# State-space products of a fusion kernel, shared between VectorE and GpSimd

## The chip, the cores and the metric

One Trainium2 chip. The kernel runs on all 8 cores at once, two batch entries a core, with no exchange between cores. The metric is the device time of the slowest core in microseconds (us).

## The reference, cut to what matters

For each of 256 tokens h, 64 complex states n and 256 time steps l, an image kernel is made from the drawn parameters, then text tokens are appended, and an attention block and a mixture of experts follow:

```python
dt = exp(log_dt);  A = -exp(inv_A_real) + 1j * A_imag
dA = (1 + A * dt / 2) / (1 - A * dt / 2)            # (256, 64)
V  = exp(log(dA)[:, :, None] * arange(256))         # dA ** l
K  = 2 * einsum('chn,hnl->chl', C * B, V).real      # (16, 256, 256)
h  = concatenate([K, txt], axis=1)                  # (16, 384, 256)
h  = h + attention(layernorm(h));  h = h + experts(layernorm(h))
```

A change of the order of these sums is inside the rounding of float32. Everything here is float32; the later products split their operands into a high and a low part.

## The kernel before, in words

The 256 tokens lie as 128 channels x two halves; the 64 states of the one half are partitions 0 to 63, those of the other 64 to 127. A time step l is written 16 a + w. V (VR and VI, real and imaginary, 128 channels x 16) holds the powers dA^w for w = 0 to 15, G (GR and GI, 128 channels x 16 steps x 2 batches) holds 2 C B dA^(16 a). TensorE sums over the states: for each channel it multiplies ZR by GR and ZI by GI, where ZR and ZI are V's halves laid beside zeros, ZI with a minus sign.

Everything up to the token blocks is in one block of five hand-ordered queues.
- SP loads the parameters and all weights.
- VectorE (from L330) makes dt, then dA in VR[:, :, 1] and VI[:, :, 1] (L358, L359), powers 2 to 15 by `squared` and `by_power` (L383 to L399), the step factors dA^16, 32, 64, 128 in step_r and step_i by `squared`, and G by doubling with `times` (L367 to L380), six instructions for a complex product: four multiplications, a subtraction, an addition. The first four steps of G are made for all channels, the other twelve in four chunks of 40, 40, 32 and 16 channels, each ending with a mark (L468). Then come the sine turns (L429 to L441), the low part of the query and key weights (L207), and two transposes that bring kps from PSUM into image (L477).
- GpSimd zeroes ZR and has one small power (L485) for the scalar factors.
- ScalarE zeroes ZI, scales two weights (L299), copies the high parts, places V in ZR and ZI (L310) and makes the sine table (L317).
- TensorE waits for each mark and makes the chunk's products (L497) into kps, for each channel two, of 32 x 32.

The end of the block holds all engines together. Then each engine runs its own hand-written list of steps (PE_STEPS, ACT_STEPS, DVE_STEPS, POOL_STEPS, SP_STEPS; first the norm of batch 0: `ln10.0`, `pos0.0`, then `xT`, `q`, `k`, `v`, the attention rounds `s` and `st`, the experts `F` and `Down`). A step waits on semaphores for what it reads. `pos` is xn at L781; `xT` on VectorE is L855; GpSimd's `wl0.0` makes the low part of the other small weights (L207); its `hb` is L971, its expert products' low parts L945. image is laid out as time step, then batch (512 per half), so a token of one batch is read with a stride.

Of the kernel before, what the change touches and what calls it, by code (L numbers as in the profile page):

```python
# [11 lines left out]
P = 128  # L12
CORES = 8
BATCH, HID, NST = 16 // CORES, 256, 64
TXT = 128
D = 256
# [13 lines left out]
CHUNK_SIZE = (40, 40, 32, 16)  # L30
CHUNK_FROM = (0, 40, 80, 112)
# [30 lines left out]
def spelled(text):  # L62
# [46 lines left out]
    ln10.0 pos0.0 xT0.0 xT1.0 ln10.1 q0.0 k0.0 pos0.1 q1.0 k1.0 v0.0 xT0.1 s0.0 s1.0 s2.0 xT1.1 s3.0 s4.0 s5.0 q0.1  # L109
# [42 lines left out]
def fusion_kernel(nc, ssm, c_ri, log_dt, txt, rby, qk_bias, rows, freq, w_up, w_down, w_small, ident_c, out):  # L152
# [4 lines left out]
    with ctx:  # L157
# [33 lines left out]
        image = sb("image", [P, HALVES, POW * AHEAD * BATCH])  # L191
# [12 lines left out]
        def low_part(eng, flat, lo, hi):  # L204
# [7 lines left out]
        inv_exp, dve_step, base_ready = (  # L212
            sem(n) for n in ("inv_exp", "dve_step", "base_ready"))
        powers_whole, chunk_whole = sem("powers_whole"), sem("chunk_whole")
        zeros_set, powers_placed = sem("zeros_set"), sem("powers_placed")
        hi_small, small_scaled = sem("hi_small"), sem("small_scaled")
        k_full, root_in, root_done, scal_ready = (
            sem(n) for n in ("k_full", "root_in", "root_done", "scal_ready"))
# [4 lines left out]
        with tok:  # L223
# [6 lines left out]
            step_r, step_i = (sb(name, [P, LEVELS, P], f32, tok) for name in ("step_r", "step_i"))  # L230
            VR, VI = sb("VR", [P, P, POW], f32, tok), sb("VI", [P, P, POW], f32, tok)
# [4 lines left out]
            kps = ps("kps", [P, GROUP * HALVES * POW], tok)  # L236

            V, G, CC = (VR, VI), (GR, GI), (C[:, 0], C[:, 1])
            base = tuple(par[:, n, :] for n in (3, 4))
            steps_of = [(step_r[:, n, :], step_i[:, n, :]) for n in range(LEVELS)]  # L240


            CHUNKS = [(first, count) for first, count in zip(CHUNK_FROM, CHUNK_SIZE)]
# [8 lines left out]
            def ahead(lo, hi, first=0, count=P):  # L252

                return tuple(part[:, first:first + count, lo:hi, :].rearrange("p j a b -> p j (a b)") for part in G)

            def stride(level, lanes, first=0, count=P):

                return tuple(part[:, first:first + count].unsqueeze(2).to_broadcast([P, count, lanes])
                             for part in steps_of[level])
# [9 lines left out]
            with nc.Block() as block:  # L269
# [16 lines left out]
                def _(act):  # L286
                    act.dma_start(par[NST:P, 0, :], log_dt[P:2 * P].partition_broadcast(NST)).then_inc(dt_in, 16)
# [6 lines left out]
                    act.activation(par[:, 1, :], par[:, 1, :], ACT.Exp).then_inc(inv_exp, 1)  # L294
                    act.wait_ge(small_in, 16)
                    act.wait_ge(scal_ready, 1)
# [8 lines left out]
                    act.wait_ge(zeros_set, 2)  # L305
                    act.wait_ge(powers_whole, 1)
                    for z, v, sign in ((ZR, VR, 1.0), (ZI, VI, -1.0)):
                        for half in range(HALVES):
                            rows_h = slice(half * NST, (half + 1) * NST)
                            act.activation(z[rows_h, :, half, :], v[rows_h], ACT.Copy, scale=sign) \  # L310
                                .then_inc(powers_placed, 1)
# [9 lines left out]
                def _(dve):  # L321
# [39 lines left out]
                    free_at = [0, 0]  # L361

# [5 lines left out]
                    def times(o, a, m):  # L368

                        turn = len(free_at) % 2  # L370
                        x, y = room(X[:, turn], o[0]), room(Y[:, turn], o[1])
                        dve.wait_ge(dve_step, count[0])
                        counted(dve.tensor_tensor(o[0], a[0], m[0], ALU.mult))
                        cross_x = counted(dve.tensor_tensor(x, a[1], m[1], ALU.mult))
                        counted(dve.tensor_tensor(o[1], a[0], m[1], ALU.mult))
                        cross_y = counted(dve.tensor_tensor(y, a[1], m[0], ALU.mult))
                        dve.wait_ge(dve_step, cross_x)
                        counted(dve.tensor_tensor(o[0], o[0], x, ALU.subtract))
                        dve.wait_ge(dve_step, cross_y)
                        free_at.append(counted(dve.tensor_tensor(o[1], o[1], y, ALU.add)))  # L380

                    def squared(o, a):

                        turn = len(free_at) % 2
                        x = room(X[:, turn], o[0])
                        dve.wait_ge(dve_step, count[0])
# [3 lines left out]
                        dve.wait_ge(dve_step, cross_x)  # L390
                        free_at.append(counted(dve.tensor_tensor(o[0], o[0], x, ALU.subtract)))
# [4 lines left out]
                    def by_power(n, count):  # L396

                        times(powers(V, n + 1, n + count + 1), powers(V, 1, count + 1), wide(power(n), count))

                    def factors():  # L400

                        red, blue, yel = (scal[:, 5 + n:6 + n] for n in range(3))
                        tmp = t[:, 0, :]
                        dve.wait_ge(scal_in, 16)
                        dve.wait_ge(rby_in, 32)
                        step(dve.tensor_scalar(tmp[:, 3:4], red, TENSION * DK, float(DK), ALU.mult, ALU.add))
                        dve.tensor_scalar(scal[:, C_EPS:C_EPS + 1], blue, 0.1 * LN_EPS, LN_EPS, ALU.mult, ALU.add) \
# [822 lines left out]
```

## Time and profile before

| | us |
|---|---|
| median of 3 runs (257.79 to 258.47) | 258.38 |
| the profiled execution | 257.45 |
| its span, slowest core (of 251.9 to 255.7) | 255.7 |
| VectorE busy | 176.7 |
| TensorE busy | 178.7 |
| ScalarE busy | 128.6 |
| GpSimd busy | 88.5 |

All times below are of that slowest core. In a timeline row stand the start, the duration, the engine (PE TensorE, PEld its weight load, DVE VectorE, ACT ScalarE, POOL GpSimd), the line, the operation, written tile <- read tiles, and its shape; `xN` says that the row stands for N in a row; in square brackets is idle time before it and what ended it. In the first 60 us TensorE is busy for no more than the state-space products.

### The profile page before, as it was taken

How to read it: one execution, taken by the hardware profiler on the slowest of the kernel's cores; microseconds unless marked ns; L12 is line 12 of the kernel's file. 1: busy time of each engine (PE TensorE's matmuls, PEld its weight loads, DVE VectorE, ACT ScalarE, POOL GpSimd, SP SyncE). 2: the span in 40 equal slices, each digit the busy share in tenths (PEclk: the TensorE clock that was granted, in tenths of full speed). 3: DMA queues.
4: the chain of work that ended last, by engine and by line, in shares of the span. 5: the costliest groups of instructions: out<-in, count | busy, mean ns of one | idle time of the engine just before them, and what ended most of it. 6: DMA issues, size and time to landing. Idle time of an engine off the chain costs nothing.

```text
span 255.7 us, 4557 instructions; the slowest of 8 cores (251.9 to 255.7 us)
## 1 busy us (share of the span) xinstructions
PE 178.7 (70%) x1689; PEld 137.2 (54%) x1689; DVE 176.7 (69%) x424; ACT 128.6 (50%) x191; POOL 88.5 (35%) x90
## 2 busy tenths in 40 slices
PE   0000000333279998899889998896999999999993
PEld 0000000332259575344333633496998999999993
DVE  2999999999979889999998395425765431322321
ACT  5200089700255964576677778742345754444440
POOL 5000000000099951655551011033554454444441
PEclk9999999999999999999999999999799999999999
DMA  3999400000003508000000000016213022331101
GB/s 93 243 338 339 151 0 0 3 3 3 3 1 145 224 4 338 35 2 4 3 6 2 4 0 0 1 31 212 75 62 112 14 106 85 123 122 65 63 0 62
DMA packets 8181, 19.65 MB, mean 77 GB/s; under 512 B 1152, under 2 KB 4960, under 8 KB 7776
## 3 DMA queue, kind: packets, MB, share of 16 engines
q1 hardware_dynamic: 7648, 18.81, 21.6%
q10 hardware_dynamic: 512, 0.56, 1.0%
q8 instruction: 13, 0.21, 0.3%
q14 instruction: 8, 0.07, 0.1%
HBM read 13.72 MB, written 0.84 MB: 57 GB/s over the span
## 4 chain that ended last, share of the span: by engine, by line
PE 51%; DVE 9%; ACT 4%; DMA 3%; POOL 2%; issue 2%; DVEq 0%; ACTq 0%
PE ring L1055 8%; PE ring L999 7%; PE ring L1000 7%; PE ring L1001 6%; PE av_ps L1072 5%; ACT probs L715 3%; PE side L999 3%; DVE m_neg L876 3%; PE side L1000 3%; PE side L1001 3%; DMA gates<-gate_dram 2%; PE av_ps L1000 2%; PE av_ps L1001 2%; PE av_ps L999 2%; DMA gate_dram<-gate_t 1%
## 5 line engine op out<-in xcount | busy, mean ns | idle before, releaser
L945 POOL TENSOR_TENSOR act_l<-gated,act_h 128x384 fp32r<-128x384 f32 x36 | 36.9, 1027 | 55.1 <-ACT act_h L668 55.0
L764 DVE TENSOR_TENSOR gated<-gated,gates 128x384 f32<-128x384 f32 x32 | 19.7, 618 | 40.6 <-ACT gated L657 35.1
L497 PE MATMUL kps<-ZR,GR 128*32 128x32 f32 x256 | 7.3, 242 | 57.8 <-DVE mark L468 57.8
L876 DVE TENSOR_REDUCE m_neg<-ring 128x2 f32<-128x768 f32 x48 | 44.3, 952 | 3.5 <-PE ring L1055 2.5
L715 ACT ACTIVATE probs<-ring 128x768 f32<-128x768 f32 x48 | 37.9, 809 | 15.0 <-PE ring L1055 11.1
L497 PEld LDWEIGHTS kps<-ZR,GR 128*32 128x32 f32 x256 | 6.8, 155 | 58.2 <-issue 48.1
L1055 PE MATMUL ring<-QK 64*128 64x384 f32 x192 | 33.9, 408 | 4.5 <-ACT probs L715 2.5
L999 PE MATMUL ring<-dn_h,act_h 128*128 128x256 f32 x108 | 31.1, 288 | 2.1 <-POOL act_l L945 2.1
L1055 PEld LDWEIGHTS ring<-QK 64*128 64x128 f32 x192 | 16.3, 184 | 28.6 <-issue 12.7
L668 ACT ACTIVATE act_h<-gated 128x384 fp32r<-128x384 f32 x36 | 18.8, 523 | 25.3 <-DVE gated L764 24.0
L1000 PE MATMUL ring<-dn_l,act_h 128*128 128x256 f32 x108 | 30.8, 285 | 0.0
L1001 PE MATMUL ring<-dn_h,act_l 128*128 128x256 f32 x108 | 30.7, 284 | 0.0
L999 PEld LDWEIGHTS ring<-dn_h,act_h 128*128 128x128 f32 x108 | 20.7, 192 | 2.5 <-ACT act_h L668 2.4
L1072 PE MATMUL av_ps<-probs,v_aug 128*32 128x384 f32 x192 | 20.5, 498 | 0.8 <-ACT probs L715 0.7
L1001 PEld LDWEIGHTS ring<-dn_h,act_l 128*128 128x128 f32 x108 | 20.9, 193 | 0.0
L1000 PEld LDWEIGHTS ring<-dn_l,act_h 128*128 128x128 f32 x108 | 20.8, 193 | 0.0
L957 POOL MEMSET QK<- 128x1536 f32 x4 | 5.5, 1386 | 37.7 <-DVE eps_attn L843 37.7
L207 POOL TENSOR_TENSOR dn_l<-dn_raw,dn_h 128x512 fp32r<-128x512 f32 x9 | 11.3, 1274 | 11.0 <-DVE m_split L886 11.0
L207 POOL TENSOR_TENSOR up_l<-up_raw,up_h 128x512 fp32r<-128x512 f32 x9 | 11.3, 1276 | 8.7 <-DVE m_split L886 8.7
L299 ACT ACTIVATE ws_raw<-ws_raw,scal 128x512 f32<-128x512 f32 x2 | 1.3, 714 | 25.2 <-DVE qkb L421 25.2
L657 ACT ACTIVATE gated<-side 128x384 f32<-128x384 f32 x18 | 8.8, 491 | 10.0 <-PE side L1001 9.8
L657 ACT ACTIVATE gated<-av_ps 128x384 f32<-128x384 f32 x18 | 8.8, 490 | 7.6 <-PE av_ps L1001 7.5
(209 smaller groups left out, 445.1 us busy)
## 6 DMA issues: line engine op xcount, KB each, us to landing
gates<-gate_dram SPq DMA_DIRECT2D x16, 384.0 KB, 3.5
up_raw<-in_w_up SPq DMA_DIRECT2D x1, 2304.0 KB, 17.9
dn_raw<-in_w_down SPq DMA_DIRECT2D x1, 2304.0 KB, 23.7
QK<-qk_h SPq DMA_DIRECT2D x8, 192.0 KB, 2.4
QK<-qk_h SPq DMA_DIRECT2D x4, 384.0 KB, 2.7
QK<-qk_l SPq DMA_DIRECT2D x8, 192.0 KB, 2.4
ws_raw<-in_w_small SPq DMA_DIRECT2D x1, 1040.0 KB, 11.3
out<-h SPq DMA_DIRECT2D x2, 384.0 KB, 2.5
```

Source lines behind the costliest of these rows:

```text
L207: return eng.tensor_tensor(l, raw, h.bitcast(f32), ALU.subtract)
L657: act.activation(gated[:, u % 3, :], up_ps[u % 2][:, 0:TOK], ACT.Gelu).then_inc(gelu_done, 1)
L668: act.activation(act_h[:, u % 3, :], gated[:, u % 3, :], ACT.Copy).then_inc(hi_done, 1)
L715: read(act.activation(probs[:, r % NP], psum(what, n, b).rearrange("p (e n) -> p e n", e=2)[:, :, 0:TOK], ACT.Exp), what, n, b, 2)
L764: dve.tensor_tensor(gated[:, u % 3, :], gated[:, u % 3, :], gates[at % GATE_RING][:, q % 2, :], ALU.mult) \
L876: read(dve.tensor_reduce(m_neg[b][:, n // NT // PART, n % NT, :, n // NT % PART], psum(what, n, b).rearrange("p (e n) -> p e n", e=2)[:, : ...
L945: pool.tensor_tensor(act_l[:, u % 3, :], gated[:, u % 3, :], act_h[:, u % 3, :].bitcast(f32), ALU.subtract).then_inc(lo_done, 1)
L999: pe.matmul(to, a[0], w[0], start=first, stop=False, **more)
L1000: pe.matmul(to, a[0], w[1], start=False, stop=False, **more)
L1001: return pe.matmul(to, a[1], w[0], start=False, stop=last, **more)
L1055: ins = pe.matmul(psum(what, n, b)[:, e * BANK:e * BANK + TOK], left[rows_e], right[rows_e, p, :], start=True, stop=True)
L1072: ins = pe.matmul(av_ps[32 * j:32 * j + 32, 0:TOK], v_aug[b][:, i, 4 * g + j, :], probs[:, (r + j // 2) % NP, j % 2, :], start=i == 0, sto ...
```

## The change

GpSimd makes G for channels 84 to 127 from 2 C B on, in SBUF, in chunks of 28 and 16 channels for steps 4 to 15. VectorE makes it for channels 0 to 83, in chunks of 24, 36 and 24 channels. For VectorE's channels copies of the step factors lie in PSUM (`held`), and the cross products too (`cross`). Their steps 8 to 15 aren't summed: G times dA^128 is left as four products, two in G and two in V's place, and TensorE adds two matmuls a channel (16 steps' columns halved) to sum them. V may be overwritten once ScalarE has placed it, which now happens in two parts, powers 0 to 8 and 9 to 15. The powers and the scalar factors are issued in another order, with waits on single instructions by number in place of a wait after each. ScalarE makes the sine turns' first step. The low part of the query and key weights moves from the block to a step `wql0.0` behind `pos0.0`. kps has its two sides exchanged and image becomes dense for each batch, so the norm and the `h` sums read it in order.

```diff
-CHUNK_SIZE = (40, 40, 32, 16)
+APART = AHEAD // 2
+OWN = 84
+DVE_CHUNKS = ((0, 24), (24, 36), (60, 24))
+POOL_CHUNKS = ((84, 28), (112, 16))
+PE_CHUNKS = ((0, "DVE", DVE_CHUNKS[0]), (0, "POOL", POOL_CHUNKS[0]), (1, "DVE", DVE_CHUNKS[1]),
+             (2, "DVE", DVE_CHUNKS[2]), (1, "POOL", POOL_CHUNKS[1]))
...
-    ln10.0 pos0.0 xT0.0 xT1.0
+    ln10.0 pos0.0 wql0.0 xT0.0 xT1.0
...
-        image = sb("image", [P, HALVES, POW * AHEAD * BATCH])
+        image = sb("image", [P, BATCH, HALVES, D])
...
+            held = ps("held", [P, 2, BANK], tok)
+            cross = ps("cross", [P, 3 * BANK], tok)
...
+                    act.wait_ge(zeros_set, 2)
+                    act.wait_ge(powers_low, 1)
+                    place(0, POW // 2 + 1)
+                    act.wait_ge(scal_ready, 1)
+                    act.wait_ge(cst_in, 32)
+                    act.activation(turns[:, :, 0, :], frq[:, :, :], ACT.Identity, scale=scal[:, C_FREQ:C_FREQ + 1])
+                    act.activation(turns[:, :, 1, :], frq[:, :, :], ACT.Identity, scale=scal[:, C_FREQ:C_FREQ + 1],
+                                   bias=quarter[:, :]).then_inc(angle, 1)
...
                     act.wait_ge(powers_whole, 1)
+                    place(POW // 2 + 1, POW)
...
+                    def own_times(o, a, m):
+                        x, y = (room(cross[:, n * BANK:(n + 1) * BANK], part) for n, part in enumerate(o))
+                        after(count[0])
+                        after(products(o, a, m, x, y))
+                        sums(o, x, y)
+                    def own_apart(first, size):
...
+                        dve.wait_ge(dve_step, count[0])
+                        counted(dve.tensor_tensor(real, gr, sr, ALU.mult))
+                        counted(dve.tensor_tensor(imag, gr, si, ALU.mult))
+                        counted(dve.tensor_tensor(real_2, gi,
+                                                  own_steps(LEVELS, APART * BATCH, first, size)[1], ALU.mult))
+                        own_whole.append(counted(dve.tensor_tensor(imag_2, gi, sr, ALU.mult)))
...
+                    crossed = square_products(power(2), power(1), aside(0))
+                    at_root.append(first_factors())
+                    after(crossed)
+                    z2 = square_difference(power(2), aside(0))
...
+                    third = products(power(3), power(1), power(2), aside(2), aside(3))
...
+                    fifth = products(five, powers(V, 1, 4), wide(power(4), 3), five_x, five_y)
...
+                    for part, z in zip(held_eighth, power(8)):
+                        counted(dve.tensor_scalar(part, z, 1.0, None, ALU.mult))
...
+                    dve.memset(mark[:, :], 0.0).then_inc(powers_low, 1)
...
+                    at_steps.append(counted(dve.tensor_scalar(held_steps[0][:, 3], step_r[:, 3, 0:OWN], 1.0, None,
+                                                              ALU.mult)))
+                    nine = powers(V, 9, POW)
+                    nine_x, nine_y = (room(z, nine[0]) for z in (kps, cross))
+                    after(products(nine, powers(V, 1, POW - 8), wide(held_eighth, POW - 9), nine_x, nine_y))
+                    after(sums(nine, nine_x, nine_y))
+                    dve.memset(mark[:, :], 0.0).then_inc(powers_whole, 1)
+                    own_times(ahead(0, 1, 0, OWN), (C[:, 0, 0:OWN], C[:, 1, 0:OWN]),
+                              [part.unsqueeze(2).to_broadcast([P, OWN, BATCH]) for part in held_base])
+                    own_times(ahead(1, 2, 0, OWN), ahead(0, 1, 0, OWN), own_steps(0, BATCH, 0, OWN))
+                    own_times(ahead(2, 4, 0, OWN), ahead(0, 2, 0, OWN), own_steps(1, 2 * BATCH, 0, OWN))
+                    for n, (first, size) in enumerate(DVE_CHUNKS):
+                        own_times(ahead(4, 8, first, size), ahead(0, 4, first, size),
+                                  own_steps(2, 4 * BATCH, first, size))
+                        if n == 0:
+                            dve.wait_ge(powers_placed, 4 * HALVES)
+                        own_apart(first, size)
                     whole_turns()
                     part_turns()
-                    dve.wait_ge(hi_small, 1)
-                    low_part(dve, ws_flat, 0, 2 * WMAT)
...
+                    pool.wait_ge(dve_step, at_steps[0])
+                    times(ahead(0, 1, OWN, others), (C[:, 0, OWN:P], C[:, 1, OWN:P]),
+                          [par[:, n, OWN:P].unsqueeze(2).to_broadcast([P, others, BATCH]) for n in (3, 4)])
+                    times(ahead(1, 2, OWN, others), ahead(0, 1, OWN, others), other_steps(0, BATCH, OWN, others))
+                    times(ahead(2, 4, OWN, others), ahead(0, 2, OWN, others), other_steps(1, 2 * BATCH, OWN, others))
+                    for first, size in POOL_CHUNKS:
+                        times(ahead(4, 8, first, size), ahead(0, 4, first, size), other_steps(2, 4 * BATCH, first, size))
+                        times(ahead(8, 16, first, size), ahead(0, 8, first, size), other_steps(3, 8 * BATCH, first, size))
+                        at_pool.append(done[0])
...
-                            for left, right in ((GR, ZR), (GI, ZI)):
+                            for left, right, lane in ((ZR, GR, 0), (ZR, VR, APART), (ZI, VI, APART), (ZI, GI, 0)):
+                                if lane and whose == "POOL":
+                                    continue
...
+                    elif what == "wql":
+                        low_part(dve, ws_flat, 0, 2 * WMAT).then_inc(qk_split, 1)
...
+                        pe.wait_ge(qk_split, 1)
```

## Rows read from the trace of the kernel before

**Rows 1.** Busy time of each engine in a stretch (x instructions), clock, DMA share.
```profile
27.10:64.40 37.30, 6.66 (x448) 6.29 (x448) 36.51 (x100) 16.12 (x9) 0.56 (x1) 1.00 0.04 13
```

**Rows 2.** Waits: engine, tile and line, releaser, us in total, times, longest.
```profile
PE kps L497 <- DVE mark L468: 57.8, 4, 48.2
```

**Rows 3.** Timeline of VectorE, first powers and factors.
```profile
13.00 0.38 DVE L387 TENSOR_TENSOR VR<-VR 128x128 f32<-128x128 f32 x1
...
18.13 0.71 DVE L375 TENSOR_TENSOR VI<-VR,VI 128x512 f32<-128x512 f32 x1
...
22.92 1.08 DVE L375 TENSOR_TENSOR VI<-VR,VI 128x896 f32<-128x896 f32 x1
...
28.51 0.28 DVE L388 TENSOR_TENSOR X<-step_i 128x128 f32<-128x128 f32 x1
...
31.57 0.14 DVE L409 TENSOR_SCALAR scal<-scal 128x1 f32<-128x1 f32 x1
```

**Rows 4.** Timeline of VectorE, end of the first chunk and start of the second.
```profile
46.34 0.82 DVE L378 TENSOR_TENSOR GR<-GR,X 128x640 f32<-128x640 f32 x1
47.07 0.82 DVE L380 TENSOR_TENSOR GI<-GI,Y 128x640 f32<-128x640 f32 x1
47.93 0.49 DVE L373 TENSOR_TENSOR GR<-GR,step_r 128x320 f32<-128x320 f32 x1
```

**Rows 5.** Timeline of VectorE from the last mark into the norm.
```profile
64.38 0.06 DVE L468 MEMSET mark<- 128x1 f32 x1
...
65.60 0.56 DVE L435 TENSOR_SCALAR X<-X 128x768 f32<-128x768 f32 x1
66.20 0.96 DVE L441 SCALAR_TENSOR_TENSOR X<-X 128x768 f32<-128x768 f32 x1
67.07 1.22 DVE L207 TENSOR_TENSOR ws_l<-ws_raw,ws_h 128x1024 fp32r<-128x1024 f32 x1
68.21 1.31 DVE L477 STREAM_TRANSPOSE image<-kps 128x512 f32<-128x512 f32 x2
69.85 0.17 DVE L843 COPY eps_attn<-scal 128x3 f32<-128x3 f32 x1 [0.34 <-PEq L269]
```

**Rows 6.** Timeline of TensorE: first chunk's first and last of 20 rows; last row.
```profile
48.16 0.33 PE L497 MATMUL kps<-ZR,GR 128*32 128x32 f32 x8 [48.16 <-DVE mark L468]
...
50.18 0.34 PE L497 MATMUL kps<-ZI,GI 128*32 128x32 f32 x8
...
65.27 0.32 PE L497 MATMUL kps<-ZI,GI 128*32 128x32 f32 x8
```

**Rows 7.** GpSimd's products by form: busy us, mean ns, idle before.
```profile
L207 POOL TENSOR_TENSOR dn_l<-dn_raw,dn_h 128x512 fp32r<-128x512 f32 x9 | 11.3, 1274 | 11.0 <-DVE m_split L886 11.0
...
L971 POOL TENSOR_TENSOR h<-image,row_b 128x256 f32<-128x256 f32 x4 | 3.4, 858 | 0.0
...
L971 POOL TENSOR_TENSOR h<-text,row_b 128x256 f32<-128x256 f32 x2 | 1.5, 730 | 0.0
```

**Rows 8.** Timeline of ScalarE: two of its four placements of V.
```profile
36.39 3.82 ACT L310 ACTIVATE ZR<-VR 64x2048 f32<-64x2048 f32 x2
```

**Rows 9.** Timeline of all engines in the first norm.
```profile
73.48 1.28 DVE L781 SCALAR_TENSOR_TENSOR xn<-xn,rstd,pe_tab 128x256 f32<-128x256 f32 x3 [0.59 <-POOL rstd L940]
...
74.84 2.59 POOL L207 TENSOR_TENSOR ws_l<-ws_raw,ws_h 128x512 fp32r<-128x512 f32 x2
...
75.40 0.49 ACT L689 ACTIVATE xT_h<-side 128x384 fp32r<-128x384 f32 x1 [2.75 <-PE side L1093]
...
75.92 0.56 DVE L855 TENSOR_TENSOR xT_l<-side,xT_h 128x384 fp32r<-128x384 f32 x1 [1.16 <-ACT xT_h L689]
```

**Rows 10.** gated in the experts: its duration ns min/median/max; one beside GpSimd.
```profile
L764 DVE TENSOR_TENSOR gated<-gated,gates x32: 536/559/1089, 175.6 to 248.1; 128x384 f32<-128x384 f32 x32
...
238.94 1.02 POOL L945 TENSOR_TENSOR act_l<-gated,act_h 128x384 fp32r<-128x384 f32 x1 [1.41 <-ACT act_h L668]
239.57 0.80 DVE L764 TENSOR_TENSOR gated<-gated,gates 128x384 f32<-128x384 f32 x1 [1.57 <-ACT gated L657]
```

More of the change, by code:

```diff
@@ L286, in _, with place @@
                 def _(act):
+                    def place(lo, hi):
+                        for z, v, sign in ((ZR, VR, 1.0), (ZI, VI, -1.0)):
+                            for half in range(HALVES):
+                                rows_h = slice(half * NST, (half + 1) * NST)
+                                act.activation(z[rows_h, :, half, lo:hi], v[rows_h, :, lo:hi], ACT.Copy, scale=sign) \
+                                    .then_inc(powers_placed, 1)
                     act.dma_start(par[NST:P, 0, :], log_dt[P:2 * P].partition_broadcast(NST)).then_inc(dt_in, 16)
@@ new lines, in _ @@
+                    after(crossed)
+                    z4 = square_difference(power(4), aside(1))
+                    after(third)
+                    third = sums(power(3), aside(2), aside(3))
+                    after(z4)
+                    crossed = square_products(power(8), power(4), aside(0))
+                    third_factors()
+                    after(third)
+                    five = powers(V, 5, 8)
+                    five_x, five_y = (room(z[:, 1], five[0]) for z in (X, Y))
@@ new lines, in _ @@
+                    dve.wait_ge(bc_in, 32)
+                    counted(dve.tensor_scalar(par[:, 3:5, OWN:P], par[:, 3:5, OWN:P], 2.0, None, ALU.mult))
+                    after(crossed)
+                    z32 = square_difference(steps_of[1], aside(2))
+                    for part, n in zip(held_base, (3, 4)):
+                        counted(dve.tensor_scalar(part, par[:, n, 0:OWN], 2.0, None, ALU.mult))
+                    after(z32)
+                    crossed = square_products(steps_of[2], steps_of[1], aside(3))
@@ new lines, in _ @@
+                    dve.tensor_scalar(qkb[:, :, 0], qkb[:, :, 0], scal[:, C_LOGIT:C_LOGIT + 1], None, ALU.mult) \
+                        .then_inc(scal_ready, 1)
+                    after(crossed)
+                    z64 = square_difference(steps_of[2], aside(3))
+                    for part, z in zip(held_steps, (step_r, step_i)):
+                        counted(dve.tensor_scalar(part[:, 0:2], z[:, 0:2, 0:OWN], 1.0, None, ALU.mult))
+                    after(z64)
+                    crossed = square_products(steps_of[3], steps_of[2], aside(0))
@@ new lines, in _ @@
+                    for part, z in zip(held_steps, (step_r, step_i)):
+                        counted(dve.tensor_scalar(part[:, 2], z[:, 2, 0:OWN], 1.0, None, ALU.mult))
+                    after(crossed + 1)
+                    z128 = square_difference(steps_of[3], aside(0))
+                    for level, factor in ((3, 1.0), (LEVELS, -1.0)):
+                        counted(dve.tensor_scalar(held_steps[1][:, level], step_i[:, 3, 0:OWN], factor, None, ALU.mult))
+                    after(z128)
@@ L480, in _, with counted @@
+                    for b in range(BATCH):
+                        dve.transpose(image[:, b].rearrange("p h (a w) -> p a h w", w=POW),
+                                      kps[:, :].rearrange("p (h w a b) -> p b a h w", h=HALVES, w=POW, b=BATCH)[:, b])
                 @block.gpsimd
                 def _(pool):
+                    done = [0]
+                    def counted(ins):
+                        done[0] += 1
+                        ins.then_inc(pool_step, 1)
+                        return done[0]
```

226 lines of the change are left out of this document (113 added, 113 removed).

## The prediction

> **What bounds the kernel now.** I read the waits first, then the stretches, then the order of instructions on each engine. Up to 69.8 us the kernel builds the state-space part, and there VectorE is the bound: it is busy 36.5 of the 37.3 us from 27.1 to 64.4, while GpSimd has one instruction in that stretch [rows 1]. TensorE spends 57.8 us waiting for VectorE's four marks [rows 2]; its own share of a chunk is short. The last products end at 64.38, and then VectorE still has the sine turns and the low part of the query and key weights before the two transposes start at 68.21. The rest of the kernel begins at 69.85 [rows 5]. TensorE's last products start before 65.3 and last 0.3 us [rows 6], so these transposes wait for VectorE's own queue and not for TensorE. What the change gains or loses in this part moves everything behind it, unless something new becomes late there.
>
> **Prices.** Independent VectorE instructions on 640 elements start 0.73 us apart, though each lasts 0.82; one that waits for its predecessor starts 0.86 after it, so a wait costs 0.13 [rows 4]. On 128 dense elements one lasts 0.28, so by the same overlap of 0.08 it costs 0.20. Between the two sizes lies 0.07 us plus 1.04 ns an element; 512 elements in V (0.61) and 896 (1.00) fit it, after the overlap. 128 elements at V's stride last 0.38 and cost 0.28; a one-element instruction costs about 0.07 [rows 3]. GpSimd takes 0.730 us for 256 elements and 1.274 for 512: 0.18 us plus 2.13 ns an element, which I round to 0.165 plus 2.17 ns; its strided form of 256 takes 0.858 [rows 7].
>
> **VectorE up to the step factors.** It starts from VI's first power at about 13.0 [rows 3]. The new order issues powers 2, 4, 3, 8, 5 to 7, then the steps 16 to 128, with other work placed where a result has to land. 21 instructions on 128 strided elements at 0.28 are 5.9 us. Six for powers 5 to 7 (384 elements, 0.47 each by the formula) are 2.9 with their short runs. 13 on 128 dense elements are 2.6. Ten of the factors' small ones are 0.7, the two larger scalings 0.5, five memsets 0.4. Twelve copies and scalings for PSUM and for GpSimd's channels are 2.3: two strided ones at 0.28, the others of 84 to 168 elements at 0.16 to 0.25. Some six waits that nothing fills are 0.6. Sum 15.9: VectorE issues the last at 28.9, and GpSimd may start at 29.1.
>
> **VectorE after that.** Powers 9 to 15: six of 896 elements at 1.00 and two waits, 6.3, to 35.2. The three wide products for 84 channels: 168, 168 and 336 elements, six instructions each and two waits of 0.13, so 1.7, 1.7 and 2.8, to 41.4. Chunk of 24 channels: six of 192 elements at 0.27 plus 0.26, then four unsummed ones of 384 at 0.47 plus a wait, 3.9, to 45.3. Chunk of 36: 2.5 plus 2.8, to 50.6. Last chunk 3.9, to 54.5. Today this point is 64.38 [rows 5]: VectorE is 9.9 us earlier, as it gives away 44 of 128 channels and the summing of the upper eight steps.
>
> **GpSimd.** Seven products of six instructions on 88, 88, 176, 224, 448, 128 and 256 elements: 42 x 0.165 = 6.9, and 8448 elements x 2.17 ns = 18.3, together 25.2. From 29.1 it ends at 54.3, next to VectorE. Its bounds: if the waits overlap as the neighbours in its rows do, about 1 us less; if its slices of G and its repeated step factors cost what the strided form costs, (0.858 - 0.165) / 256 = 2.7 ns an element, it takes 29.7 and ends at 58.8. I take the dense price, as most of its slices are runs of 4 to 16 elements or whole temporaries.
>
> **Do they disturb each other?** This trace shows both cases. gated has two inputs in SBUF and lasts 0.536 to 0.559 when undisturbed; started at 239.57 in the middle of a GpSimd product that ended at 239.96 it lasted 0.80, that is, it ended 0.41 behind GpSimd's end [rows 10]. So two SBUF inputs wait for GpSimd. But xT_l reads one operand in PSUM, ran inside GpSimd's ws_l (74.84 to 77.43), and lasted 0.56 for the same 384 elements [rows 9]. The change gives every VectorE instruction between 29 and 54.5 just this form, so I take no stretch, for either engine. The sine turns do meet GpSimd's last instruction perhaps; they run from 54.5 to 56.0 (0.56 and 0.96 [rows 5]) while VectorE would wait for TensorE anyway, so even a wait of 0.7 is covered.
>
> **The price of PSUM.** xT_l, with a PSUM input, costs no more than gated without one (0.56 against 0.559 [rows 9, 10]), so the sum has nothing for it. No row shows VectorE writing products to PSUM; I bound that from below by nothing, and from above by the 0.08 that a strided operand adds to 128 elements (0.28 against 0.20 [rows 3]). 54 instructions touch PSUM behind the step factors (6 for the powers, 36 in six summed products, 12 unsummed), so up to 4.3 us. I take zero, since the row with a PSUM input is the nearest. The Trainium skill speaks against the change here: "VectorE: DVE Perf Modes", section on the TRN2 errata, gives a vector instruction a fixed 58 cycles with its source in SBUF and 120 with its source in PSUM, and at 0.96 GHz 54 instructions would be an estimated 3.5 us slower by it. The 0.56 us row does not agree with that.
>
> **TensorE.** 40 channels take from 48.16 to about 50.3, so a channel's two products cost 53 ns [rows 6]. VectorE's channels now have four, two of them with half the columns: at most 107 ns, at least 80; I take the upper. The second VectorE chunk (36 channels, 3.9) starts at 50.7 and ends at 54.5, just in time. The last one, 24 channels, is 2.6: 57.1. Then GpSimd's last 16 at 53 ns, 0.85, and 0.2 to the end: 58.1. With cheap half-width products 57.6. So the transposes now wait for TensorE, at 58.1 in place of 68.21: 10.1 us earlier. GpSimd's end may slip by 2.8 us (54.3 to 57.1) without a cost.
>
> **ScalarE.** Four placements took 7.7, of which one pair is 3.82 [rows 8]. The first nine powers are 9/16, 4.3, from 24 to 28.3. Two turns are about 0.5 each (an activation of 384 took 0.49 [rows 9]); the rest of its nine instructions before the turn to the sine is under 16.1 - 7.7 = 8.4 [rows 1, 8], weights' high copy of dn included, though that stays behind the placements. So the powers 9 to 15 are placed by 41.2 at the latest; VectorE needs that before it overwrites V at about 43.3. ScalarE is covered with 2 us to spare.
>
> **The moved low part.** 1.22 us leave VectorE's path before the transposes (within the 10.1). It now follows pos0.0, that is, the three xn instructions that end at 74.76. VectorE idled 1.16 us there, waiting for xT_h [rows 9]. 1.22 against 1.16 costs 0.1. GpSimd's own ws_l, two SBUF inputs like it, starts at 74.84, and VectorE can issue some 0.15 before that; GpSimd then starts 1.1 late, which its memsets absorb. The dense image shortens two xn and GpSimd's four h instructions; rstd from GpSimd ends later than those xn do, so that pays nothing.
>
> **Sum.** 10.1 less 0.1 is 10.0 us. The profiled execution took 257.45 (span 255.7, 1.75 around it), so 247.45; it lay 0.93 under the median of 258.38, and against that median the forecast is 248.4.
>
> **The rivals.**
> A, GpSimd is late: the strided price, end at 58.8. TensorE's last 16 channels then start there, 59.9, so 1.8 later: 250.2. For it: short runs and broadcast operands that no row has, and an exact balance on paper. Against it: 2.8 us of slack.
> B, PSUM costs: 4.3 us on VectorE's chain by the upper bound, 252.7. For it: no row of a write. Against it: xT_l.
> C, ws_l collides: GpSimd gets in first, as its memset ends only 0.1 behind VectorE's xn. VectorE then waits one GpSimd instruction of 1.3 and xT_l comes 1.3 late: 249.7.
> D, the other side: also the instructions with one operand in PSUM shut out GpSimd, or the reverse, so the two queues run one after the other from 29.1. VectorE's 25.4 and GpSimd's 25.2 then end at 79.7, TensorE some 1.1 later, 12.6 later than 68.21: 271. It decides from 10 us of mutual stretch on. xT_l undisturbed inside ws_l speaks against it, and ws_l too kept its length.
> That the change doesn't do what it says: the transposes come earlier, but the next part is late for another reason, such as the loads. SP has everything long before; I see nothing for this.
>
> **How the numbers follow.** Forecast 0.55, A 0.2, B 0.1, C 0.1, D with its like 0.04, gain fully lost 0.01. Only D is slower. 0.3% (0.8 us) is about what a measurement here can tell from no change, and the cases other than D lie far beyond it. The range starts at 246.5 (half-width products cheap, 0.5; VectorE's unfilled waits, 0.6 and twelve of 0.13, mostly at nothing, 1.4) and reaches over A and C to B's 252.7.
>
> **What would show it.** Right: VectorE issues its last step copy near 29; its products in 35 to 54 keep 0.07 us plus 1.04 ns an element; GpSimd is busy without gaps from 29 to 54 with 224 elements at 0.65 us; the transposes wait for TensorE and start near 58. Wrong: VectorE instructions in that stretch that end with GpSimd's (D); a fixed 0.06 to 0.08 more on each (B); GpSimd ending behind 57 with TensorE idle before its last chunk (A); the low part of 2.5 us instead of 1.2 (C).

## The result, and the profile after

The changed kernel takes 256.0 us (median of 5 runs, 255.26 to 256.7) against 258.38 (257.79 to 258.68): a ratio of 0.9911, interval 0.9885 to 0.9938. That is 2.3 us faster, where 10 were forecast and 246.5 was the low and 252.7 the high end of the range. Of the profiled run the slowest core is core 0 (254.4 us); its rows follow. All ratios are of fast executions; two executions of the kernel before beside x1_sum and x5_order, 275.39 and 271.81 us with a granted clock of 0.86 to 0.87 on cores of one die, are left out.

VectorE and GpSimd did what the sum said, and a little more. In VectorE's timeline (start, duration) the last copy of a step factor, a product of the first chunk, the last product, and the transposes:

```profile
27.97 0.23 DVE L556 TENSOR_SCALAR held<-step_r 128x84 f32<-128x84 f32 x1
...
41.03 0.35 DVE L407 TENSOR_TENSOR GI<-GR,held 128x192 f32<-128x192 f32 x1
41.29 0.35 DVE L408 TENSOR_TENSOR cross<-GI,held 128x192 f32<-128x192 f32 x1
...
52.86 0.55 DVE L492 TENSOR_TENSOR VI<-GI,held 128x384 f32<-128x384 f32 x1
...
66.10 1.31 DVE L578 STREAM_TRANSPOSE image<-kps 128x512 f32<-128x512 f32 x2 [11.24 <-PE kps L632]
```

VectorE's last product ends at 53.4, 11 us before the mark of [rows 5], and then it waits 11.24 us for TensorE. GpSimd's timeline, one multiplication, one addition and its last instruction:

```profile
41.49 0.95 POOL L597 TENSOR_TENSOR Y<-GI,step_r 128x448 f32<-128x448 f32 x1
42.40 1.14 POOL L599 TENSOR_TENSOR GR<-GR,Y 128x448 f32<-128x448 f32 x1
...
50.13 0.73 POOL L601 TENSOR_TENSOR GI<-GI,Y 128x256 f32<-128x256 f32 x1
```

It is done at 50.9. So both had finished by 53.4, while TensorE's last products start at 65.7 and end at 66.0. These are all the rows of TensorE's timeline in that stretch that name idle time ahead of them:

```profile
44.50 0.34 PE L632 MATMUL kps<-GR,ZR 128*32 128x32 f32 x8 [44.50 <-DVE VI L492]
...
49.33 0.27 PE L632 MATMUL kps<-GI,ZI 128*32 128x32 f32 x2 [1.62 <-issue]
...
53.05 0.24 PE L632 MATMUL kps<-VR,ZR 128*32 128x16 f32 x2 [1.81 <-issue]
...
56.78 0.24 PE L632 MATMUL kps<-VR,ZR 128*32 128x16 f32 x2 [1.81 <-issue]
...
60.51 0.24 PE L632 MATMUL kps<-VR,ZR 128*32 128x16 f32 x2 [1.80 <-issue]
...
64.24 0.24 PE L632 MATMUL kps<-VR,ZR 128*32 128x16 f32 x2 [1.80 <-issue]
```

Five stops of 1.6 to 1.8 us, and "issue" says that nothing in the profile ended them: no semaphore, no other engine. They are 3.73 us apart on this core, from the first to the last. Counting the x of all rows between them, they stand ahead of matmul instruction 220, 348, 476, 604 and 732 of 848 (each product in float32 is two such instructions, each with its weight load). Two of the intervals, in the view by stretches, show what is constant:

```profile
53.05:56.78 3.73, 1.92 (x128) 1.80 (x128) 1.78 (x3) 0.89 (x1) 0.00 (x0) 1.00 0.02 4
56.78:60.51 3.73, 1.93 (x128) 1.81 (x129) 0.00 (x0) 0.00 (x0) 0.00 (x0) 1.00 0.02 4
```

Each holds 128 matmul instructions and 128 loads, 256 instructions, done in 1.92 us, whether VectorE works beside them or not. The clock column says 1.00, but this core's records of the clock begin only at 76.8 us, with a rise. Core 2 has records for the same stretch, and its stops end at 48.26, 51.98, 55.44 and 59.17:

```profile
48.26:51.98 3.72, 1.44 (x128) 1.30 (x128) 3.62 (x11) 0.00 (x0) 2.11 (x4) 1.00 0.02 4
55.44:59.17 3.73, 1.92 (x129) 1.80 (x129) 0.00 (x0) 0.00 (x0) 0.00 (x0) 0.50 0.02 4
```

With a granted clock of 1.00 (2.4 GHz) 128 instructions are done in 1.44 us and the stop behind them lasts 2.29; with 0.50 (1.2 GHz) they take 1.92, as on core 0, and the stop lasts 1.81. So core 0 was at the lower level, and the period is 3.7 us at both: the clock does not set it. The 4 GB/s over 3.73 us (the last column) are about 16 KB, 64 bytes for each of the 256. The DMA view of 28 to 67 us has those transfers, 6 packets of 0.10 MB together:

```profile
q8 instruction: 6, 0.10, 1.1%
```

**Theory S**, formed from this: TensorE waits for its own instructions. They come in blocks of 256, a block every 3.7 us, and a burst of short products uses one up in 1.9. Theory P is that VectorE's and TensorE's traffic in PSUM slows TensorE, theory T that the narrow tiles or the use of V do.

### The profile page after: what moved, and what is told of

Its sections match the earlier page's. It is cut to its first block, busy times and chain, and to the rows that moved or that the text cites. A ratio compares the mean times of both kernels' runs of the same rounds, so it can differ in the third digit from the quotient of the medians.

```text
span 254.4 us, 5278 instructions; the slowest of 8 cores (250.9 to 254.4 us)
## 1 busy us (share of the span) xinstructions
PE 184.0 (72%) x2025; PEld 142.0 (56%) x2025; DVE 164.4 (65%) x422; ACT 131.0 (51%) x197; POOL 111.2 (44%) x132
## 4 chain that ended last, share of the span: by engine, by line
PE 48%; DVE 11%; ACT 4%; DMA 3%; issue 3%; POOL 3%; DVEq 0%; ACTq 0%
PE ring L1184 8%; PE ring L1128 6%; PE ring L1129 6%; PE ring L1130 6%; PE av_ps L1201 5%; DVE m_neg L1006 3%; ACT probs L845 3%; PE side L1128 3%; PE side L1129 3%; PE side L1130 3%; DMA gates<-gate_dram 2%; PE av_ps L1129 2%; PE av_ps L1130 2%; PE av_ps L1128 2%; DVE h L966 1%
## 5 line engine op out<-in xcount | busy, mean ns | idle before, releaser
L632 PE MATMUL kps<-GR,ZR 128*32 128x32 f32 x256 | 10.6, 241 | 44.5 <-DVE VI L492 44.5
L632 PEld LDWEIGHTS kps<-GR,ZR 128*32 128x32 f32 x256 | 8.6, 156 | 44.5 <-issue 44.5
L216 POOL TENSOR_TENSOR dn_l<-dn_raw,dn_h 128x512 fp32r<-128x512 f32 x9 | 11.3, 1282 | 10.9 <-DVE m_split L1016 10.9
L216 POOL TENSOR_TENSOR up_l<-up_raw,up_h 128x512 fp32r<-128x512 f32 x9 | 11.3, 1278 | 9.0 <-DVE m_split L1016 9.0
L632 PE MATMUL kps<-VR,ZR 128*32 128x16 f32 x168 | 8.2, 215 | 7.2 <-issue 7.2
L315 ACT ACTIVATE ZR<-VR 64x1152 f32<-64x1152 f32 (+1 forms) x4 | 4.5, 1116 | 16.8 <-DVE mark L529 16.0
## 6 DMA issues: line engine op xcount, KB each, us to landing
ws_raw<-in_w_small SPq DMA_DIRECT2D x1, 1040.0 KB, 10.9
```

The source lines that it names most:

```text
L216: return eng.tensor_tensor(l, raw, h.bitcast(f32), ALU.subtract)
L632: ins = pe.matmul(to, left[:, c].rearrange("p h w -> p (h w)"), right[:, c] if lane else right[:, c].rearrange("p a b -> p (a b)"), start= ...
```

## The experiments

In all of them "pairs" are matmul instructions with their loads. Start of the transposes is given as the mean over the 8 cores of the profiled run: 67.9 before, 65.5 in the change.

**x1_sum**, VectorE sums the upper eight steps again. 512 pairs in place of 848. The cross products' regions in PSUM are laid one and a half banks apart in place of one, as they are larger; x5_order and all that build on x1_sum or x5_order have this too.

```diff
-                        x, y = (room(cross[:, n * BANK:(n + 1) * BANK], part) for n, part in enumerate(o))
+                        x, y = (room(cross[:, n * 3 * BANK // 2:(n + 1) * 3 * BANK // 2], part) for n, part in enumerate(o))
...
-                        if n == 0:
-                            dve.wait_ge(powers_placed, 4 * HALVES)
-                        own_apart(first, size)
+                        own_times(ahead(8, 16, first, size), ahead(0, 8, first, size),
+                                  own_steps(3, 8 * BATCH, first, size))
+                        at_own.append(count[0])
...
-                                if lane and whose == "POOL":
+                                if lane:
```

> The upper eight steps are summed by VectorE again (six instructions a chunk in place of four), so TensorE has 512 matmul instructions in place of 848; the sharing with GpSimd and the operands in PSUM stay. Theory S (the supply of TensorE's instructions, 128 pairs every 3.7 us, is what it waits for): VectorE's products end 3.6 us later, near 57, no gap of 1.8 us stands behind that, the transposes start at 58.5 to 60, and the kernel takes 249 to 251 us. Rival P (VectorE's and TensorE's traffic in PSUM slows TensorE): the gaps stay, about one for each 128 instructions, transposes near 64. Rival T (VectorE reads and writes of V, or the narrow tiles): as S for the gaps, since V is no longer read.

Measured 249.4 us, ratio 0.9682 (0.9658 to 0.9706). VectorE's turns start at 57.37, the transposes at 59.8. More work on VectorE and less on TensorE gave 6 us over the change. Gaps did not quite go: on the slowest core two are left (1.65 and 0.70 us), ahead of pairs 348 and 476.

**x2_skip**, the change without TensorE's two added matmuls a channel: the upper eight steps of 84 channels keep one of four products.

```diff
-                                if lane and whose == "POOL":
+                                if lane:
```

> Left out: TensorE's two added matmuls a channel, so the upper eight steps of 84 channels keep one of their four products. VectorE works as in the change. Theory S: no gaps once VectorE is done; the transposes start within 3.5 us of its last product at 53.3, at 55.5 to 57, about 9 us earlier than in the changed kernel. Rival P: gaps of 1.8 us stay while VectorE or ScalarE are active, so a start of 58 or later.

Measured 246.97 us in one run. The transposes start at 56.8 to 58.0 on the eight cores, so 8 us of the change's nearly 13 between VectorE's last product and the transposes are these matmuls. I had the transposes at 55.5 to 57, and my "no gaps" was wrong: on the slowest core stops of 2.28 and 1.38 us stand ahead of pairs 348 and 476, the first while VectorE works, the second with VectorE idle.

**x3_more**, the kernel before with 848 pairs: the two products of channels 0 to 83 done twice, so their sums are doubled.

```diff
-                            for left, right in ((GR, ZR), (GI, ZI)):
+                            for left, right, again in ((GR, ZR, 0), (GR, ZR, 1), (GI, ZI, 1), (GI, ZI, 0)):
+                                if again and four >= 84:
+                                    continue
...
-                                                    start=left is GR, stop=left is GI)
+                                                    start=left is GR and not again, stop=left is GI and not again,
+                                                    skip_group_check=True)
```

> The kernel before, with each of the two matmuls of channels 0 to 83 done twice (these channels' sums are doubled), so 848 matmul instructions; no operand in PSUM on VectorE, no narrow tile, V not read. Theory S: TensorE gets gaps of 1.8 us between bursts of 128, and ends 18 us behind the first burst of some 220, near 69 to 70; the transposes start 1 to 2 us later than 68.2. Rivals P and T: no gap inside a chunk, each chunk of 40 lasts 4.3 us in one piece, the transposes stay at 68.2.

Measured 258.82 us in one run, transposes at 68.7. TensorE's rows of its slowest core that have idle time ahead of them:

```profile
47.74 0.44 PE L499 MATMUL kps<-ZR,GR 128*32 128x32 f32 x16 [47.74 <-DVE mark L468]
...
52.01 0.22 PE L499 MATMUL kps<-ZI,GI 128*32 128x32 f32 x2 [1.22 <-issue]
...
54.72 0.44 PE L499 MATMUL kps<-ZR,GR 128*32 128x32 f32 x16 [1.65 <-DVE mark L468]
...
58.92 0.27 PE L499 MATMUL kps<-ZI,GI 128*32 128x32 f32 x2 [1.52 <-issue]
...
62.37 0.27 PE L499 MATMUL kps<-ZI,GI 128*32 128x32 f32 x2 [1.52 <-issue]
...
66.10 0.27 PE L499 MATMUL kps<-ZI,GI 128*32 128x32 f32 x2 [1.79 <-issue]
```

The stops came as S says, ahead of pairs 220, 476, 604 and 732, in a kernel that has no operand of VectorE in PSUM, no narrow tile and no read of V. P and T fall. At pair 348 there was none on this core, since TensorE had just waited for a mark; on six of the others there was a short one, of 0.1 to 0.85 us. I had put the end 1.3 us too late, and the transposes moved 0.8 us in place of 1 to 2: time in which TensorE waits for data still brings in a block.

**x4_alt**, the change with its added matmuls reading the upper half of G in place of V, so two of the upper steps' products count twice and two not at all.

```diff
-((ZR, GR, 0), (ZR, VR, APART), (ZI, VI, APART), (ZI, GI, 0))
+((ZR, GR, 0), (ZR, GR, APART), (ZI, GI, APART), (ZI, GI, 0))
...
-                                                    right[:, c] if lane else right[:, c].rearrange("p a b -> p (a b)"),
+                                                    right[:, c, lane:].rearrange("p a b -> p (a b)") if lane else right[:, c].rearrange("p a b -> p (a b)"),
...
```

> The changed kernel, its two added matmuls reading the upper half of G in place of V (so two of the four products of the upper steps are taken twice and two left out): the same number, sizes and places. Theory S: nothing changes, gaps of 1.8 us, transposes at 65 to 66. Rival T, the part that blames V: the gaps go, transposes before 60.

Measured 256.46 us in one run, transposes at 65.7; on the slowest core five stops of 1.35 to 2.08 us ahead of the same five pairs. Whether the added matmuls read V or G does not matter.

**x5_order**, x1_sum with GpSimd's second chunk ahead of VectorE's third in TensorE's order.

```diff
-    (2, "DVE", DVE_CHUNKS[2]),
     (1, "POOL", POOL_CHUNKS[1]),
+    (2, "DVE", DVE_CHUNKS[2]),
```

> As x1_sum, but TensorE takes GpSimd's second chunk ahead of VectorE's third. Theory S: behind VectorE's last product only 96 instructions are left in place of 160, fewer than the 128 of one supply, so the last gap (0.70 us) goes and 0.85 us of work with it: transposes 1.5 to 1.8 us earlier than in x1_sum, at 59.1 to 59.4, and the kernel 247.7 to 248.2 us. Rival (TensorE's chunks are bound by their products' speed): 0.85 us, 248.6.

Measured 249.73 us, ratio 0.9654 (0.9595 to 0.9713); transposes at 60.3, no earlier than in x1_sum. Both the forecast (59.1 to 59.4, kernel 247.7 to 248.2) and the rival missed. TensorE's rows with idle time on the slowest core:

```profile
44.96 0.34 PE L632 MATMUL kps<-GR,ZR 128*32 128x32 f32 x8 [44.96 <-DVE GI L413]
...
51.55 0.34 PE L632 MATMUL kps<-GR,ZR 128*32 128x32 f32 x8 [3.59 <-DVE GI L413]
...
55.31 0.27 PE L632 MATMUL kps<-GI,ZI 128*32 128x32 f32 x2 [1.62 <-issue]
...
59.04 0.27 PE L632 MATMUL kps<-GI,ZI 128*32 128x32 f32 x2 [1.53 <-issue]
```

The number left after the last product is not what counts. Pair 208 ended at 48, and TensorE then waited for data until 51.55 with 12 pairs to go to a border of its blocks. The border at 220 was crossed at 51.7, the block behind 348 was there 3.6 us later, at 55.31, and the one behind 476 again 3.73 later, at 59.04. So a block seems to be asked for only when the block directly ahead of it is begun. (The expectation of y1_pad below says "two ahead", but its times are worked out with one.) The same core's DMA shows it. Each of these blocks is a transfer of 16 KB on the instruction queue, and 164 GB/s over a tenth of a microsecond is the start of one:

```profile
46.70:46.80 0.10, 0.10 (x24) 0.10 (x19) 0.10 (x1) 0.00 (x0) 0.10 (x1) 1.00 0.60 164
46.80:52.60 5.80, 2.21 (x165) 2.07 (x161) 5.70 (x12) 0.00 (x0) 3.57 (x6) 0.90 0.00 0
52.60:52.70 0.10, 0.10 (x25) 0.10 (x19) 0.09 (x1) 0.00 (x0) 0.00 (x0) 0.50 0.80 164
...
56.40:56.50 0.10, 0.10 (x8) 0.06 (x8) 0.10 (x1) 0.00 (x0) 0.00 (x0) 0.50 0.78 164
```

One starts 0.6 us behind pair 92 (46.18), none in the 5.8 us in which TensorE mostly waits for data, the next 1.0 us behind pair 220 and the next 1.1 us behind pair 348. In the change and in all ten experiments, on every core, each of these stops ended 1.2 to 1.6 us behind the end of such a transfer.

**x6_back**, x5_order with the low part of the query and key weights in the block again, ahead of the transposes.

```diff
-    ln10.0 pos0.0 wql0.0 xT0.0
+    ln10.0 pos0.0 xT0.0
...
                     part_turns()
+                    dve.wait_ge(hi_small, 1)
+                    low_part(dve, ws_flat, 0, 2 * WMAT).then_inc(qk_split, 1)
```

> As x5_order, but the low part of the query and key weights stands in the block again, behind the sine turns, ahead of the transposes. If the step in the norm costs 0.1 us as forecast, x6 is slower than x5 by 1.0 us, since VectorE has no 1.2 us left in front of the transposes (turns end near 58.9, TensorE near 59.2). If instead its meeting with GpSimd's ws_l (3.50 us in place of 2.59) costs something, GpSimd's ws_l is 2.6 us again and the first attention round starts 0.5 us or more earlier against the transposes, so x6 is within 0.5 us of x5.

Measured 250.16 us, ratio 0.9666 (0.9615 to 0.9717), not to be told from x5_order. The transposes start at 60.2, as before: the 1.2 us lie under TensorE's last stop, which I had not counted. GpSimd's two ws_l take 2.58 us here and 3.52 in x5_order, but from the transposes to the first attention round both need 16.1 us on their quickest cores. The meeting of the two low parts is real, and no cost of it can be seen.

**x7_share**, x5_order with 72 channels on VectorE and 56 on GpSimd.

```diff
-OWN = 84
-DVE_CHUNKS = ((0, 24), (24, 36), (60, 24))
-POOL_CHUNKS = ((84, 28), (112, 16))
+OWN = 72
+DVE_CHUNKS = ((0, 24), (24, 32), (56, 16))
+POOL_CHUNKS = ((72, 40), (112, 16))
```

> As x5_order, with 72 channels on VectorE (24, 32, 16) and 56 on GpSimd (40, 16). VectorE then ends its products at 54.9 in place of 57.4, GpSimd at 55.2 in place of 50.9, and the last two chunks are 128 instructions together. Theory S: transposes at 57.5 to 58.5, 1 to 1.7 us before x5, kernel 246.3 to 247.2 us. Rival (GpSimd slower than its rows): GpSimd behind 57, no gain over x5.

Measured 248.8 us, ratio 0.9608 (0.9552 to 0.9665), transposes at 58.1, GpSimd's end at 55.0. The transposes came as expected, the kernel's median 1.6 us above what I drew from them; against the runs of before on its own chip (258.32) it is 9.5 us faster.

**x9_sbuf**, x1_sum with held and cross in SBUF, so that VectorE's products have two inputs there.

```diff
-            held = ps("held", [P, 2, BANK], tok)
-            cross = ps("cross", [P, 3 * BANK], tok)
+            held = sb("held", [P, 2, BANK], f32, tok)
+            cross = sb("cross", [P, 3 * BANK], f32, tok)
```

> As x1_sum, with held and cross in SBUF in place of PSUM, so that VectorE's products have two inputs in SBUF while GpSimd works. If two such inputs wait for a GpSimd product that reads SBUF, as gated did (0.80 in place of 0.56 us), the two engines run in turn: VectorE's last product comes 10 to 20 us later (67 to 77), and single instructions on 192 elements last up to 1 us in place of 0.35; kernel 260 to 268 us. Rival (no exclusion, or VectorE always first): VectorE unchanged at 57.4, only GpSimd later, kernel within 4 us of x1_sum.

Measured 262.27 us in one run, transposes at 71.7, 11.8 us later than in x1_sum, as expected. VectorE and GpSimd beside each other in the timeline:

```profile
47.15 1.40 POOL L601 TENSOR_TENSOR GI<-GI,Y 128x448 f32<-128x448 f32 x1
47.58 1.18 DVE L405 TENSOR_TENSOR GR<-GR,held 128x192 f32<-128x192 f32 x1
48.62 0.41 POOL L594 TENSOR_TENSOR GR<-GR,step_r 128x128 f32<-128x128 f32 x1
48.68 0.56 DVE L406 TENSOR_TENSOR cross<-GI,held 128x192 f32<-128x192 f32 x1
```

The same 192 elements that took 0.35 us last 1.18, to 0.2 behind GpSimd's end at 48.55. GpSimd's additions of 448 elements grow from 1.14 to 1.40. So the tiles in PSUM are what lets the two engines work side by side; without them this sharing lost more than it gave (262.27 against 258.32 before).

**y1_pad**, x5_order with 8 matmuls more at TensorE's start, whose result is not read.

```diff
+            idle = ps("idle", [P, GROUP], tok)
...
                     pe.wait_ge(powers_placed, 4 * HALVES)
+                    for c in range(8):
+                        z = ZR[:, c].rearrange("p h w -> p (h w)")
+                        pe.matmul(idle[0:GROUP, :], z, z, start=True, stop=True)
```

> As x5_order, with 8 matmuls more at TensorE's start (16 matmul instructions and as many weight loads, into a PSUM tile that nothing reads): more work, at a time when TensorE waits anyway. In the trace of the change and of three experiments TensorE's unexplained stops stand before its 220th, 348th, 476th and 604th product, whatever those are. Theory S, sharpened: instructions come in blocks of 256 (128 products with their loads), and a block is asked for when the block two ahead of it is begun, 3.7 us before it is there. Then the stops move to 204, 332, 460 of the chunks' products; the block from 332 is asked for at about 49.4 in place of 51.7, so its stop goes, the last stop is short, and the transposes start at 57.8 to 58.3, 1.5 to 2 us before x5_order's 60.2; kernel 247.5 to 248.3 us. Rival (the stops hang on what the instructions do or on other engines): same places in the work as in x5_order, the kernel unchanged or 0.1 to 0.2 us later.

Measured 247.17 us, ratio 0.9578 (0.9547 to 0.9609), transposes at 58.2. TensorE's rows with idle time, slowest core:

```profile
38.76 1.06 PE L623 MATMUL idle<-ZR 128*32 128x32 f32 x16 [38.76 <-ACT ZI L316]
...
45.76 0.34 PE L636 MATMUL kps<-GR,ZR 128*32 128x32 f32 x8 [5.93 <-DVE GI L414]
...
50.34 0.26 PE L636 MATMUL kps<-GI,ZI 128*32 128x32 f32 x4 [1.59 <-issue]
...
52.45 0.31 PE L636 MATMUL kps<-GR,ZR 128*32 128x32 f32 x8 [1.85 <-DVE GI L414]
...
57.34 0.27 PE L636 MATMUL kps<-GR,ZR 128*32 128x32 f32 x8 [1.91 <-DVE GI L414]
```

The one "issue" stop left stands at pair 220 of the stream, which is 204 of the chunks' own, and it lies in time in which VectorE's next chunk was not ready anyway. The two later ones are gone (on one of the eight cores 0.27 us is left ahead of pair 476), and the last chunk waits for VectorE again. Adding work brought the transposes 2.1 us forward, as S had it; the kernel came out 0.3 us below what I had forecast, and its ratio's interval still touches that of x5_order. This is the experiment that decides for S in its sharper form: only the position in the stream and the time of crossing changed. The dummy matmuls did not work through the clock: on cores 0 to 3, whose pairs kept the lower level's pace of 13.4 ns throughout, the transposes start at 58.1 to 58.9, on the others at 57.8 to 58.7.

**y3_76**, 76 channels on VectorE and 52 on GpSimd.

```diff
-OWN = 72
-DVE_CHUNKS = ((0, 24), (24, 32), (56, 16))
-POOL_CHUNKS = ((72, 40), (112, 16))
+OWN = 76
+DVE_CHUNKS = ((0, 24), (24, 32), (56, 20))
+POOL_CHUNKS = ((76, 32), (108, 20))
```

> As x7_share, with 76 channels on VectorE (24, 32, 20) and 52 on GpSimd (32, 20), so that GpSimd's first chunk is ready 1.8 us earlier. Theory S: first block asked for at about 45.7, then 3.7 us for each, so the products 476 to 512 can't start before 56.9 whatever the engines do, and the transposes start at 57.4 to 57.8, 0.3 to 0.7 us before x7_share; kernel 248.2 to 248.6. Rival (GpSimd's or VectorE's last product decides): they end 0.6 to 1 us earlier than in x7_share and the whole of it is gained.

Measured 246.69 us, ratio 0.9561 (0.9534 to 0.9589), transposes at 57.2 on average (56.3 to 58.0). Of the versions that compute all sums it is the fastest, 11.3 us below the kernel before by the ratio. On seven of the eight cores a stop of 0.31 to 0.88 us is left ahead of pair 476, which starts at 55.7 to 57.2. Both my figures were too late, the transposes (57.4 to 57.8) by 0.2 us and the kernel (248.2 to 248.6) by 1.5: the transposes gained 0.9 us over x7_share, where S had 0.3 to 0.7 and the rival up to 1. S's bound of 56.9 for pair 476 did not hold, as the first block came 2.8 to 3.3 us behind pair 92 and not 3.7. Between S and its rival this run says little.

## Why the prediction was wrong, step by step

| step | forecast | measured |
|---|---|---|
| last copy of a step factor starts | 28.9 | 28.0 |
| VectorE's last product done | 54.5 | 53.4 |
| GpSimd's last product done | 54.3 | 50.9 |
| instructions with PSUM, extra cost | 0 | 0 |
| mutual stretch of VectorE and GpSimd | 0 | 0 |
| TensorE's last product | 58.1 | 66.0 |
| transposes earlier by | 10.1 | 2.1 (core 0), 2.4 (mean) |
| moved low part | 0.1 | 0 to 0.1 |

**The step that failed is "TensorE": the price of its added matmuls, and with it the time of its last product, 58.1 forecast and 66.0 measured.** I took 53 ns a channel from the first chunk of the kernel before, 40 channels in 2.13 us, and multiplied it up to 84 channels with four products each. That price is right inside a burst at the clock's lower level: 128 pairs take 1.92 us, 15 ns a pair with the end of the last one, 13.4 by their starts. But it is a price from a burst of 160 pairs with 4.6 us of waiting behind it, in which the next blocks came in. With 848 pairs and no pause the supply sets the pace: 3.73 us for 128, 29 ns a pair. From the first product at 44.5, 220 pairs at the burst's price take 2.9, and from their last start to the next one the first stop takes 1.9, to 49.3; four blocks at 3.73 bring pair 732 to 64.2; the last 116 pairs take 1.6 and 0.3 to their end: 66.1, where 66.0 was measured. The rows of before showed the bursts alone; what was missing was the question for how long the rate had been seen, and at what instruction count. The forecast had TensorE as the last to finish, but neither it nor a rival had TensorE slower than its burst.

**The rest of the sum.** VectorE's chain was 1.1 us too long, 0.9 of it ahead of the last copy of a step factor (27.97); which terms were too large there stays open. The 54 instructions with an operand in PSUM keep 0.07 us plus 1.04 ns an element (0.26 to 0.27 apart for 192), so the zero was right and bound B fell. The Trainium skill, "VectorE: DVE Perf Modes", section on the TRN2 errata, with its 62 cycles more for a source in PSUM does not agree with these rows any more than with those of before. GpSimd's multiplications cost 1.7 ns an element, from 0.57 for 224 and 0.95 for 448, less than my 2.17, which fits its additions and subtractions (0.65 and 1.14); they were priced too high by 2.6 us in all (5632 elements), which paid nothing, as GpSimd was not the last to finish. For the same reason rival A, a strided price, fell: GpSimd was done at 50.9 and not at 58.8. Of rival C the meeting is there, but it is GpSimd that waits: VectorE's low part keeps its 1.22 us, and GpSimd's two take 3.50 in place of 2.59, with no cost that x6_back could find.

**Rival D** was rightly given little, as x9_sbuf shows by taking away its reason: the exclusion that gated showed in [rows 10] holds for two inputs in SBUF, and not with one in PSUM. There it costs 11.8 us, close to the 12.6 that I had worked out for it.

**The part behind the block** kept its length within 1.3 us. The transposes' gain, on average over the cores of one execution, and the kernel's gain, from the ratio against 258.3, side by side:

| version | transposes earlier by | kernel faster by |
|---|---|---|
| the change | 2.4 | 2.3 |
| x1_sum | 8.0 | 8.2 |
| x5_order | 7.6 | 8.9 |
| x7_share | 9.8 | 10.1 |
| y1_pad | 9.7 | 10.9 |
| y3_76 | 10.7 | 11.3 |

x2_skip is the change with the added matmuls left out and nothing else: its transposes come 10.6 us earlier, and its one run is 10.7 us below the median of before beside it. So without that term the rest of the forecast (10.0 us) comes out, near enough. The part of the change that cost is the unsummed upper steps: they save VectorE 3.5 to 4 us and cost TensorE 336 pairs.

## What to carry to other kernels

A rate that is read from a short burst is no rate for a long one: ask of each row how many instructions in a row it stands for, and what the engine did just before. Where an engine has hundreds of instructions that last less than their own fetching, its count is the price, and it pays to let that engine start early and cross the borders of its blocks while it would wait anyway. Work taken from one engine should be put where the count, not only the busy time, is low.

## What the runs showed of the hardware

- TensorE's instructions arrive in blocks of 256. Where a stop stood at two borders in a row (the stream is not aligned with the block's start), they lay 3.45 to 4.0 us apart, mostly 3.73, with pairs of 13.4 ns at the clock's lower level and of less at the higher one. Behind a border that was crossed without a stop the next block came after 2.8 to 4.0 us. All of TensorE's stops without a releaser in the state-space products lay ahead of pairs 220, 348, 476, 604 and 732 of the stream, in the change and in all ten experiments, on all cores. The Trainium skill, "Advanced Engine Details and Errata", section "ISA Cache", speaks of lines of 16 KB, 256 instructions, which is the distance seen; it gives TensorE 128 KB of them, while these stops look like one block in use and one on its way, the 32 KB that it gives the other engines, and here the runs decide.
- A block's transfer starts about 1 us (0.6 to 1.7 where a stop followed) behind the first pair of the block directly ahead of it, lasts 0.9 to 1.5, and its first pair can start 1.2 to 1.6 us later. Time does not bring it: in x5_order none started in the 5.8 us between the one behind pair 92 and the one behind pair 220.
- A product of VectorE with one operand in PSUM and one in SBUF ran beside GpSimd's for 22 us without a stretch of either; with both in SBUF single instructions went from 0.35 to 1.18 us.
- In the first norm the same three transposing matmuls take 0.90 us on core 0 of the change and 0.55 on core 3 of before. The clock column gives 1.00 for both stretches, but the traces' first record of the clock, a rise to the full level, lies at 76.8 us on the one, behind these matmuls, and at 73.5 on the other, ahead of them. In either kernel three of the eight cores need 0.8 to 1.1 us more from the transposes to the first attention round: 1, 5 and 7 before, 0, 3 and 7 in the change. They are the ones whose first rise comes at 75.4 or later; on the others it comes at 73.6 or earlier. That split fits all 16 cores, so the lower level (1.2 GHz) in the norm is the likely price; no run changed it by itself. A clock column of 1.00 ahead of a core's first record says nothing. Why the rise comes late on some cores stays open.
